# Top-p threshold from the largest excluded candidate, and a pair of masses prepared on GpSimd

## What was changed

The cut is no longer the smallest included candidate but the largest excluded one (`next_below`), and the masks use "greater than" in its place. The lacking mass and its lower bound come from one instruction of VectorE, which adds `tail` to a pair that GpSimd has multiplied out. The third and fourth test are merged into one, `lack >= mass_test`. The branch derives the smallest included candidate itself.

```diff
@@ first_guess, GpSimd
                 beside(pool.tensor_scalar(tenth, mass, 1.0 - TOP_P, None, mul))
+                beside(pool.tensor_scalar(off_total[:, par, :], dropped[:], mass, None, mul))
@@ names
-            none, eighth, least, short = (tests[:, i:i + 1] for i in (0, 1, 2, 3))
-            cut_test, mass_test, most = (tests[:, i:i + 1] for i in (5, 8, 11))
-            left, right = tests[:, 0:4], tests[:, 2:12:3]
+            none, eighth, lack, least, next_below, mass_test = (tests[:, i:i + 1] for i in (0, 1, 2, 4, 6, 8))
+            left, right, lack_and_least = tests[:, 0:3], tests[:, 4:9:2], tests[:, 2:5:2]
@@ window_cut
-                link(dve.tensor_scalar(lack, total, TOP_P - 1.0, tail, mul, add))
+                chain[0] += 1
+                dve.tensor_scalar(lack_and_least, off_total[:, par, :], tail, None, add).then_inc(dve_seq, 1)
                 width = N // PIECES
                 for i in range(PIECES):
                     chain[0] += 1
                     dve.max(small[:, 8 * i:8 * i + 8], below[:, i * width:(i + 1) * width]).then_inc(dve_seq, 1)
-                chain[0] += 2
-                dve.tensor_scalar(least, total, -ROUND, lack, mul, add).then_inc(dve_seq, 1)
-                dve.tensor_scalar(most, total, ROUND, lack, mul, add).then_inc(dve_seq, 1)
@@ test
-                link(dve.scalar_tensor_tensor(out=tmp_n, in0=window_sum[:, 0:n], scalar=lack, in1=top_n, op0=is_ge, op1=add))
-                link(dve.tensor_reduce(cut_test, tmp_n, AX.X, ALU.min))
-                link(dve.scalar_tensor_tensor(out=tmp_n, in0=top_n, scalar=cut_test, in1=top_n, op0=is_ge, op1=mul,
+                link(dve.scalar_tensor_tensor(out=tmp_n, in0=window_sum[:, 0:n], scalar=lack, in1=top_n, op0=is_ge, op1=mul))
+                link(dve.tensor_reduce(next_below, tmp_n, AX.X, ALU.max))
+                link(dve.scalar_tensor_tensor(out=tmp_n, in0=top_n, scalar=next_below, in1=top_n, op0=is_gt, op1=mul,
                                               accum_out=mass_test))
-                link(dve.tensor_scalar(short, mass_test, cut_test, None, sub))
-                link(dve.scalar_tensor_tensor(out=flags[:], in0=left, scalar=none, in1=right, op0=add, op1=is_ge,
+                link(dve.scalar_tensor_tensor(out=flags[:, 0:3], in0=left, scalar=none, in1=right, op0=add, op1=is_ge,
                                               accum_out=bad[:, 0:1]))
@@ grade
-                link(dve.tensor_reduce(missed, flags[:, 0:3], AX.X, ALU.max))
-                link(dve.tensor_scalar(cut, cut_test, 1.0, None, mul))
+                n = 8 * WIDE
+                link(dve.tensor_reduce(missed, flags[:, 0:2], AX.X, ALU.max))
+                link(dve.tensor_scalar(empty, window_sum[:, n:n + 1], lack, missed, is_lt, ALU.max))
+                link(dve.tensor_scalar(missed, empty, 1.0, None, mul))
+                link(dve.scalar_tensor_tensor(out=window_tmp[:], in0=window_sum[:, 0:n], scalar=lack, in1=window[:],
+                                              op0=is_ge, op1=add))
+                link(dve.tensor_reduce(cut, window_tmp[:], AX.X, ALU.min))
...
+                link(dve.tensor_scalar(b2, next_below, cut, None, is_ge))
@@ search, the masking pass
-                dve.scalar_tensor_tensor(out=e, in0=e, scalar=cut_test, in1=e, op0=is_ge, op1=mul,
+                dve.scalar_tensor_tensor(out=e, in0=e, scalar=next_below, in1=e, op0=is_gt, op1=mul,
                                          accum_out=kept[:, t:t + 1]).then_inc(masked, 1)
```

More of the change, by code:

```diff
@@ L156, in program @@
         minus_half = sb("minus_half", [P, 1])
+        dropped = sb("dropped", [P, 2])
+        off_total = sb("off_total", [P, BUFS, 2])
         def build_tile(tile, tiles=2):
@@ L345, in _ @@
             pe.wait_ge(loaded_w, 16 * 5)
-            pe.wait_ge(consts, 4)
+            pe.wait_ge(consts, 6)
             for half in range(2):
@@ L745, in _ @@
             pool.memset(minus_half[:], -0.5).then_inc(consts, 1)
-            pool.wait_ge(consts, 4)
+            pool.memset(dropped[:, 0:1], TOP_P - 1.0).then_inc(consts, 1)
+            pool.memset(dropped[:, 1:2], TOP_P - 1.0 - ROUND).then_inc(consts, 1)
+            pool.wait_ge(consts, 6)
             def add_z(step, p):
@@ L1038, in _ @@
                                                          ALU.is_ge, ALU.is_gt)
-            goal, low, high, mid, mass, up, gate, cut, tail, lack, over, spare = (s[:, i:i + 1] for i in range(12))
-            none, eighth, least, short = (tests[:, i:i + 1] for i in (0, 1, 2, 3))
-            cut_test, mass_test, most = (tests[:, i:i + 1] for i in (5, 8, 11))
-            left, right = tests[:, 0:4], tests[:, 2:12:3]
+            goal, low, high, mid, mass, up, gate, cut, tail, spare, over, empty = (s[:, i:i + 1] for i in range(12))
+            none, eighth, lack, least, next_below, mass_test = (tests[:, i:i + 1] for i in (0, 1, 2, 4, 6, 8))
+            left, right, lack_and_least = tests[:, 0:3], tests[:, 4:9:2], tests[:, 2:5:2]
             b2 = flags[:, 3:4]
@@ L1061, in window_cut @@
             def window_cut(e, par, rounds, between=lambda: None):
-                total, top = mass_of[:, par:par + 1], top_of[:, par:par + 1]
+                top = top_of[:, par:par + 1]
                 link(dve.scalar_tensor_tensor(out=below[:], in0=e, scalar=top, in1=e, op0=is_le, op1=mul, accum_out=tail))
-                link(dve.tensor_scalar(lack, total, TOP_P - 1.0, tail, mul, add))
+                chain[0] += 1
+                dve.tensor_scalar(lack_and_least, off_total[:, par, :], tail, None, add).then_inc(dve_seq, 1)
                 width = N // PIECES
@@ L1157, in general_cut @@
                 link(dve.tensor_scalar(cut, high, 1.0, None, mul))
-                link(dve.tensor_scalar(cut_test, high, 1.0, None, mul))
                 link(dve.tensor_scalar(lack, goal, 1.0, None, mul))
@@ L1168, in drop_ties_in_order @@
                 link(dve.scalar_tensor_tensor(out=e, in0=below[:], scalar=cut, in1=e, op0=ALU.not_equal, op1=mul))
+                link(dve.scalar_tensor_tensor(out=e, in0=e, scalar=cut, in1=e, op0=is_ge, op1=mul))
+                link(dve.memset(next_below, 0.0))
             def drop_few_ties(e):
```

## The program it belongs to

```python
h = relu(layernorm(x))
R = adj + I; R = R / R.sum(-1)
Xf = Xa = h; Z = 0
for n in range(2):
    probs = softmax((Xa @ W1.T @ W2.T) @ (Xa @ W3.T).T)
    sp = probs sorted downwards; cs = cumsum(sp)
    keep = cs - sp < 0.9          # mass above the element is under 0.9
    A = probs * keep; A = A / max(A.sum(-1), 1e-12)
    Xf = R @ Xf
    Xa = A @ Xa
    Z = Z + Xf @ U1[n].T + Xa @ U2[n].T
out = x + layernorm(h + Z) * ln_g + ln_b
```

## The kernel as it stood

| what | before |
|---|---|
| time, median of 3 runs | 1939.28 us (1938.28 to 1939.47) |
| time of the profiled execution | 1935.1 us, span 1933.3 us |
| VectorE busy | 1714.3 us (89%), 4163 instructions |
| TensorE busy | 1606.6 us (83%) |
| ScalarE busy | 1375.9 us (71%) |
| GpSimd busy | 1204.4 us (62%), 2362 instructions |
| VectorE in the chain that ended last | 55% (GpSimd 19%, PE 9%) |
| VectorE idle before the pass at L1065, waiting for a guess | 42.0 us: 32.5 in 7 waits on L902, 9.4 in 2 waits on L868 |
| tiles whose search entered the branch | 7 of 64 |
| of these, with ties dropped (L1172) | 3 |

### Profiler output for the unedited kernel

The page is one execution under the profiler, slowest core; times in us unless marked ns, Lnnn a source line. Parts: engine busy times, 40 slices in busy tenths (PEclk is TensorE's granted clock), DMA queues, the critical chain, the costliest instruction groups (busy, mean ns, idle before and its releaser), DMA issues.

```text
span 1933.3 us, 26058 instructions
## 1 busy us (share of the span) xinstructions
PE 1606.6 (83%) x8028; PEld 1189.3 (62%) x8028; DVE 1714.3 (89%) x4163; ACT 1375.9 (71%) x1551; POOL 1204.4 (62%) x2362
## 2 busy tenths in 40 slices
PE   5479999899999899998828939876997898899985
PEld 2156777676776676777306727654775676676765
DVE  6799999999999999994459989999999998999978
ACT  4587888788888688883277828765886787787841
POOL 0666666266666366661278847765887688788841
PEclk9689999899999999999868969988999899899998
DMA  5145555355554445556002202221222222222243
GB/s 187 44 175 175 183 173 169 122 181 177 171 174 170 161 166 175 176 188 232 6 1 91 94 1 93 94 87 35 85 85 82 93 88 93 64 90 83 81 138 97
DMA packets 67237, 231.06 MB, mean 120 GB/s; under 512 B 6672, under 2 KB 28368, under 8 KB 62160
## 3 DMA queue, kind: packets, MB, share of 16 engines
q1 hardware_dynamic: 61824, 161.50, 25.8%
q10 hardware_dynamic: 5200, 67.29, 9.4%
HBM read 216.45 MB, written 12.32 MB: 118 GB/s over the span
## 4 chain that ended last, share of the span: by engine, by line
DVE 55%; POOL 19%; issue 11%; PE 9%; ACT 5%; DVEq 1%; DMA 1%; POOLq 0%; ACTq 0%
DVE small L1070 11%; DVE below L1065 10%; DVE bufs L1026 8%; DVE bufs L1223 7%; POOL g L855 3%; DVE window L1088 3%; DVE small L1087 3%; PE ps_adj L474 2%; PE ps_turn L450 2%; POOL top_of L901 1%; PE ps_logits L415 1%; DVE bad_any L1053 1%; ACT unused L636 1%; POOL g L897 1%; ACT bufs L624 1%
## 5 line engine op out<-in xcount | busy, mean ns | idle before, releaser
L656 ACT ACTIVATE probs_t<-ps_turn 128x512 f32<-128x512 f32 x512 | 288.6, 597 | 318.6 <-PE ps_turn L450 305.4
L450 PE MATMUL ps_turn<-eye_sb,bufs 128*128 128x128 f32 x2048 | 325.6, 304 | 210.5 <-DVE bufs L1223 168.4
L461 PE MATMUL ps_att<-probs_t,xa 128*128 128x256 f32 x1920 | 429.9, 382 | 1.4 <-ACT probs_t L656 1.4
L450 PEld LDWEIGHTS ps_turn<-eye_sb,bufs 128*128 128x128 f32 x2048 | 239.3, 152 | 303.8 <-DVE bufs L1223 187.6
L461 PEld LDWEIGHTS ps_att<-probs_t,xa 128*128 128x128 f32 x1920 | 360.0, 190 | 90.9 <-issue 42.4
L1070 DVE MAX8 small<-below 128x8 f32<-128x256 f32 x1040 | 346.2, 410 | 2.2
L1065 DVE SCALAR_TENSOR_TENSOR below<-bufs,top_of 128x4096 f32<-128x4096 f32 x65 | 291.4, 4482 | 42.0 <-POOLq L902 32.5
L426 PE MATMUL ps_logits<-k_sb,q_sb 64*128 64x512 f32 x1024 | 265.6, 636 | 59.4 <-DVE bufs L1026 59.3
L1026 DVE TENSOR_SCALAR_CACHE_REDUCE bufs<-ps_logits 128x1024 f32<-128x1024 f32 x256 | 301.4, 1211 | 9.1 <-PE ps_logits L426 8.2
L1223 DVE SCALAR_TENSOR_TENSOR bufs<-bufs,tests 128x4096 f32<-128x4096 f32 x64 | 286.7, 4479 | 12.6 <-remote 5.9
L624 ACT ACTIVATE bufs<-bufs,neg_max 128x2048 f32<-128x2048 f32 x128 | 254.6, 1993 | 16.3 <-DVE neg_max L1032 16.3
(11 more groups left out here) (232 smaller groups left out, 2117.6 us busy)
## 6 DMA issues: line engine op xcount, KB each, us to landing
adj_buf<-adj_t SPq DMA_DIRECT2D x256, 512.0 KB, 4.5
xf<-adj ACTq DMA_DIRECT2D x32, 2048.0 KB, 8.0
z_sum<-z_pair SPq DMA_DIRECT2D x30, 128.0 KB, 1.8
xa<-x SPq DMA_DIRECT2D x8, 256.0 KB, 5.6
bufs<-x SPq DMA_DIRECT2D x1, 2048.0 KB, 18.3
x_shifted<-bufs SPq DMA_DIRECT2D x1, 2048.0 KB, 6.2
xa_next<-fin SPq DMA_DIRECT2D x16, 128.0 KB, 2.0
xf_next<-fin SPq DMA_DIRECT2D x16, 128.0 KB, 2.1
```

The costliest lines, as they stand in the source:

```text
L450: mm = pe.transpose(ps_turn[:, f % 2, j * P:(j + 1) * P], bufs[:, buf, blk * P:(blk + 1) * P], eye_sb[:])
L461: mm = pe.matmul(ps_att[:, 0:2 * P], xa[:, j, :], probs_t[:, j, :], start=(j == 0), stop=(j == NT - 1))
L656: act.activation(probs_t[:, 4 * f:4 * f + 4, par * P:(par + 1) * P], ps_turn[:, f % 2, :].rearrange("p (j i) -> p j i", i=P), ACT.Copy).th ...
```

## Timing with the edit

Change in run time: -0.2%.

The changed kernel takes 1934.74 us (median of 19 runs, 1932.34 to 1937.27); the kernel before took 1938.28 us beside it (19 runs, 1935.72 to 1939.82). The ratio is 0.998, with a 95% interval from 0.9974 to 0.9987: faster by 0.2%, some 4 us, where 15 us were forecast (the terms of the forecast's sum add up to 1923.3 us, given as about 1924). The time lies inside the stated range of 1909 to 1942 us. The profiled executions differ still less, with spans of 1932.9 and 1933.3 us.

A forecast was written before the change was run, and what follows sets the result against it. The prediction took VectorE to bound the kernel where the change acts. Its sum was 1939.3 - 33 (realised saving) + 8 (longer grading) + 9 (further failed tiles), about 1924 us, range 1909 to 1942.

The forecast's parts named there:

- VectorE bounds the kernel where the change acts: VectorE is busy 89% of the span and in each tile's search waits for little but its own results.
- The saving per search: In VectorE's search of each tile, three terms get shorter: 65 x 0.36 + 72 x 0.25 = 41 us.
- forecast's counts of 65 and 72: Multipliers in the predicted saving: 65 times 0.36 us, and 72 times 0.25 us for the last test's difference.
- GpSimd's extra multiply is beside its chain: On GpSimd, the added multiply, about 0.2 us a tile, was said to stand beside its chain.
- I take 33 us of the 41 as realised: Some tiles wait for GpSimd's guess anyway (42 us), above all early in the second step, so 33 us were counted.
- The cost of the longer grading: In the branch for failed tiles, grading gains four small instructions, about 0.97 us, 8 times: 8 us.
- the number of failed tiles: Seven tiles of 64 fail; one or two more were expected, most likely one, costing 9 us.
- the stricter test of the window: Window of 32 must also hold the first excluded value; four or more further failures would cost 36 us and over.

## Looking back

### Why the prediction was wrong

The main cause of the small gain: the change shortens VectorE's work in both steps of the layer, but in the second step the tiles that do not fail go mostly at the pace of GpSimd, and the change gave GpSimd one instruction more, a multiply. The multiply, put alone into the kernel before, made it 8 us slower (1944.92 us against 1936.83, ratio 1.0046, interval 1.0033 to 1.006); 6.3 us of this lie in a stretch of 28 tiles of step 2, from the 33rd to the 61st masking pass (the last pass over a tile): 801.9 became 808.2 us. Taken out of the changed kernel again, with its two values made by VectorE, it brought the ratio to the kernel before from 0.998 to 0.9958 (interval 0.9944 to 0.9971).

Step by step:

- **"VectorE bounds the kernel where the change acts" was right for the first step alone.** Between the first masking pass and the thirtieth, step 1 became 12.3 us shorter (740.5 to 728.2 us), and tiles without a wait became 0.61 us shorter each. In step 2 the stretch of 28 tiles took 801.9 us before and 802.7 us with VectorE's shorter tests and no multiply on GpSimd, though VectorE's busy time there was 5.9 us less (13.7 us less for the searches; an estimated 5.2 us of it given back by the longer gradings of failed tiles). The busy share could not show this, not even by stage: VectorE was busy 96% of the stretch of step 1 and 94% of that of step 2. What the trace before did show was GpSimd's round: where GpSimd waits for no other engine it takes 51.7 us for two tiles, against VectorE's 49.9 us.
- **The saving per search was right.** 0.25 us between the pass and the first MAX8 became 0.14, 5.48 us from there to the next tile's work became 5.23, and the test of 0.25 us went; with the forecast's counts of 65 and 72 that is 41 us in all.
- **"GpSimd's extra multiply is beside its chain" failed.** No instruction waits for it, but it takes 0.28 us of an engine that in step 2 had none to spare: between 1360 and 1760 us GpSimd waited 20.6 us for other engines. In the stretch of 28 tiles it added 6.3 us to the kernel before, and its removal took 6.2 us from the changed kernel. Two further multiplies added 10.1 us. Placing it at the head of the next guess, where GpSimd also waits for its result, changed the stretch by 0.7 us, and leaving most of GpSimd's sums of finished pairs out of step 2, some 17 us of its work, made the stretch 10.2 us shorter and the kernel 10 us faster.
- **"I take 33 us of the 41 as realised" was mis-sized, and is the largest miss.** It rested on the 42 us that VectorE waited for guesses before, read as a local loss early in step 2. That 22.8 us of it stood before a single tile was right to leave aside; the waits at six further tiles were the sign that VectorE and GpSimd were almost level through the whole step. After the change there are 23 waits and 56.5 us for the last guess alone. Of some 19 us that VectorE's searches were shorter in each step, step 1 to its last masking pass shows 8.8 us (785.1 to 776.4 us), and step 2 became 6.5 us longer (874.2 to 880.7). From the net 3.5 us, the 8.8 us of longer gradings and the 6.2 us of the multiply, an estimate by subtraction gives some 18 us realised, not 33: 15 us short, for the reason above, that GpSimd's guesses set the pace of most tiles of step 2.
- **Why step 1 shows no more than 8.8 us is accounted from the trace, not tested.** Two failed tiles give back 0.9 us each. The idle time of VectorE before the maximum of a tile rose from 7.8 to 10.1 us, most of it released by nothing that the profile shows, and another such wait of 1.6 us stands before one masking pass. The last three tiles wait 2.0 us longer for guesses, and the last masking pass 2.2 us longer.
- **The cost of the longer grading was right, the number of failed tiles was not.** A grading took 1.10 us more (1.64 to 2.74 us), 8.8 us in 8 gradings where 8 were forecast. Tiles 10 and 21 took 0.2 us more from pass to pass where their neighbours took 0.6 us less, and the branch of one failed tile, which also saves a test, grew from 6.97 to 7.84 us. Six of the gradings fall in the stretch of 28 tiles in step 2, an estimated 5.2 us that hides a gain there: between the kernel before with the multiply added and the changed kernel, which give GpSimd the same work, the 23 tiles that do not fail became 4.2 us shorter and the five failed ones 4.9 us longer. And 7 tiles of 64 fail as before: the stricter test of the window costs nothing on these inputs. The forecast had put 9 us on one more failed tile, an error that by luck made up for a part of the other two.

So of the three terms of the forecast (33 us gained, 8 and 9 us lost), the gain was some 15 us too large, the 8 us came, the 9 us did not, and a cost of some 6 us, GpSimd's multiply, was missing.

### What to carry to other kernels

Add up an engine's round in each stage before giving it work: its own instructions, the time in which another engine's passes hold it up, and the waits for its own results. If these fill a tile's period, an instruction that nobody waits for costs most of its length (6.3 us of 7.8 here), and moving it within the round gained little here. A pair of engines that are nearly level shows in a few short waits at scattered tiles; there a saving on one of them alone buys little, and the engine with a low busy share over the whole kernel (GpSimd's 62%) may be the one to relieve.

### What the runs showed of the hardware

- For that reason the mean of a group on GpSimd says little of its cost. The multiply's group shows 884 ns for one in the changed kernel, and 495 ns where it alone was added to the kernel before, while its spacing in the timeline is 0.28 us. The Trainium skill, "Perfetto Trace Analysis", section "GPSIMD Engine Instruction", says to time these by the start-to-start spacing of consecutive instructions rather than by the reported duration; here the spacing times the 28 tiles of the stretch gives 7.8 us, near the measured 6.3 us, and the group's mean would give 14 us.
- VectorE's small instructions on 128x1 cost about 0.12 us from start to start when none waits for the one ahead (before: 0.12; with the pair made on VectorE 619.37 to 619.50), and about 0.25 us when each waits.
